# From pair 12 on, couples meet half embeddings of four fields, and two products are added before one sum

### What does this kernel compute?

```python
e = jnp.stack([tbl_f[ids[:, f]] for f in range(32)], axis=1)         # 512 x 32 x 64
row, col = np.triu_indices(32, k=1)                                  # 496 pairs of fields
z = jnp.einsum('bni,oni,bno->bn', e[:, row], kernel, e[:, col])      # kernel: 64 x 496 x 64
h = jnp.concatenate([z, dense_ctx], axis=1)                          # 512 x 512
h = jnp.maximum(h @ W_top1 + b_top1, 0.0)                            # 512 -> 512
h = jnp.maximum(h @ W_top2 + b_top2, 0.0)                            # 512 -> 256
y = h @ W_top3                                                       # 512 x 1
```

### What was edited?

Couples of the pairs 12 to 15 with earlier pairs become "quads": one field of the pair is multiplied by four kernel slices of 64x32 (half of the embedding, fields 4n to 4n+3), and the result meets a tile that holds that half of those four fields. The second half gives a second product, which goes to a ring `half`; GpSimd adds it to the first in place, and one sum with a selector of 32 partitions takes the place of two. There are 52 quad couples in 13 groups of four; each group has two additions of 128x1024 and one sum. The number of couples stays 128. The half tiles are built in `e_quad` by 56 DMAs of 64 KB from SBUF to SBUF, eight for each of seven quads. The ring of kernel slices shrinks from six groups to four. A quad group is summed at least ten couples after its end, a plain one three, in bursts of two groups; what is left is summed after the last couple.

```diff
--- before.py
+++ after.py
+PAIR, INSIDE, QUAD = range(3)
+QUAD_FROM = 12
+QUADS = PAIRS // 2 - 1
+CHUNK_ROWS = 32
 COUPLES = []
-for _q in range(PAIRS):
-    COUPLES += [(_q, _p) for _p in range(_q)]
-    if _q % 2:
-        COUPLES.append((_q, None))
...
+_plain = []
+for _q in range(QUAD_FROM):
+    _plain += [(_q, PAIR, _p, None) for _p in range(_q)] + [(_q, INSIDE, None, None)] * (_q % 2)
+for _i in range(0, len(_plain), 2):
+    _group(_plain[_i:_i + 2], 2)
+for _q in range(QUAD_FROM, PAIRS, 2):
+    _quads = [(_k, _n) for _k in (_q, _q + 1) for _n in range(_q // 2)]
+    _rest = [(_q + 1, PAIR, _q, None), (_q + 1, INSIDE, None, None)]
+    for _i in range(0, len(_quads), 2):
+        _group([(_k, QUAD, _n, _half) for _half in range(2) for _k, _n in _quads[_i:_i + 2]], 4)
+        if _rest and _rows % CHUNK_ROWS == CHUNK_ROWS - 2:
+            _group(_rest, 2)
+            _rest = []
+    if _rest:
+        _group(_rest, 2)
 NC = len(COUPLES)
-COUPLES_THROUGH = [sum(c[0] <= q for c in COUPLES) for q in range(PAIRS)]
...
+SEL_W, SEL4_W = 62, 60
...
+P_RING, H_RING = 12, 6
+def ends(g):
+    return GROUPS[g][0] + (4 if GROUPS[g][1] else 2)
+def second_half(k):
+    return COUPLES[k][1] == QUAD and COUPLES[k][3] == 1
+def home(k):
+    g = GROUP_OF[k]
+    if second_half(k):
+        return (2 * QUAD_GROUPS.index(g) + (k - GROUPS[g][0]) % 2) % H_RING
+    return (2 * g + (k - GROUPS[g][0]) % 2) % P_RING
...
+LAG, QUAD_LAG, BURST = 3, 10, 2
+BURST_AFTER = {}
+_next = 0
+for _k in range(NC):
+    _ready = _next
+    while _ready < NG and ends(_ready) + (QUAD_LAG if GROUPS[_ready][1] else LAG) <= _k + 1:
+        _ready += 1
+    _ready = min([_ready] + [g for g in range(_next + 1, NG) if GROUPS[g][2] != GROUPS[_next][2]])
+    if _ready - _next >= BURST or _ready > _next and GROUPS[_ready - 1][3] + (
+            4 if GROUPS[_ready - 1][1] else 2) == CHUNK_ROWS:
+        BURST_AFTER[_k] = range(_next, _ready)
+        _next = _ready
+LAST_GROUPS = range(_next, NG)
...
 WEIGHTS_AT = 10
...
         idx = sb("idx", [P, 2 * GATHERED * NB], I32)
-        const = sb("const", [P, P + SEL_W])
-        identity, selector = const[:, 0:P], const[:, P:P + SEL_W]
+        const = sb("const", [P, P + SEL_W + SEL4_W])
+        identity = const[:, 0:P]
+        selector, selector4 = const[:, P:P + SEL_W], const[:, P + SEL_W:]
         row_numbers = sb("row_numbers", [TABLE_P, ROW_CHUNKS])
         rows = sb("rows", [P, GATHERED, NB, 2 * EMBED])
         e_pair = sb("e_pair", [P, PAIRS, BATCH])
         k_sb = sb("k_sb", [P, K_RING * K_GROUP, P])
...
+        half = sb("half", [P, H_RING, 2 * BATCH])
...
+        table = half[0:TABLE_P, 0:ONEHOTS // 2].rearrange("p r (n k e) -> p (r n) k e", n=2, k=ROW_CHUNKS)
+        e_quad = sb("e_quad", [P, OH_RING, BATCH])
+        onehot = e_quad[0:TABLE_P]
...
+            def build_quad(n):
+                sp.wait_ge(e_done, max(2 * n + 2, ONEHOT_AT[-1] + 1))
+                for i in range(4):
+                    for h in range(2):
+                        rows_in = slice(64 * (i % 2) + 32 * h, 64 * (i % 2) + 32 * h + 32)
+                        sp.dma_start(e_quad[32 * i:32 * i + 32, 2 * n + h, :],
+                                     e_pair[rows_in, 2 * n + i // 2, :]).then_inc(quad_built[n], 16)
+            built = 0
             for g in range(K_GROUPS):
+                while g >= K_RING and built < QUADS and FIRST_OF[2 * built + 1] <= K_GROUP * (g - K_RING + 1):
+                    build_quad(built)
+                    built += 1
                 if g < K_EARLY:
...
+            for g in QUAD_GROUPS:
+                for i in range(2):
+                    first = GROUPS[g][0] + i
+                    to, of = prod[:, home(first), :], half[:, home(first + 2), :]
+                    pool.wait_ge(prod_done, first + 3)
+                    nc.gpsimd.tensor_tensor(to, to, of, ALU.add).then_inc(added, 1)
...
+            quads = 0
+            for k in range(NC):
+                q, kind, n, h = COUPLES[k]
+                g = GROUP_OF[k]
+                within = k - GROUPS[g][0]
+                if k == 0 or k == FIRST_OF[q]:
                     dve.wait_ge(e_done, q + 1)
-                if c >= P_RING:
-                    dve.wait_ge(summed, ((c - P_RING) // BURST + 1) * 2 * BURST // STRIPS)
-                dve.wait_ge(t_done, c + 1)
-                if p is not None:
-                    meets = e_pair[:, p:p + 1, :].broadcast_to([P, 2, BATCH])
+                if kind == QUAD and n >= quads:
+                    dve.wait_ge(quad_built[n], 8 * 16)
+                    quads = n + 1
+                if within == 0 and g >= P_RING // 2:
+                    dve.wait_ge(summed, g - P_RING // 2 + 1)
+                if within == 2 and QUAD_GROUPS.index(g) >= H_RING // 2:
+                    wait_for_addition(dve, QUAD_GROUPS.index(g) - H_RING // 2)
+                dve.wait_ge(t_done, k + 1)
+                if kind == QUAD:
+                    meets = e_quad[:, 2 * n + h:2 * n + h + 1, :].broadcast_to([P, 2, BATCH])
+                elif kind == PAIR:
+                    meets = e_pair[:, n:n + 1, :].broadcast_to([P, 2, BATCH])
                 else:
                     meets = e_pair[:, q - 1:q + 1, :]
+                ring = half if second_half(k) else prod
                 nc.vector.tensor_tensor(
-                    prod[:, c % P_RING].rearrange("p (n b) -> p n b", n=2), t_ps[:, c % T_RING], meets,
+                    ring[:, home(k)].rearrange("p (n b) -> p n b", n=2), t_ps[:, k % T_RING], meets,
                     ALU.mult).then_inc(prod_done, 1)
...
-            def sum_up(first):
-                chunk, within = divmod(first, CHUNK)
-                r = within // STRIPS
+            def sum_up(g):
+                first, quads, chunk, row = GROUPS[g]
+                if quads:
+                    select, width = selector4[:, SEL4_W - 32 - row:SEL4_W - row], 4
+                else:
+                    select, width = selector[:, SEL_W - 32 - row:SEL_W - row], 2
                 for s in range(STRIPS):
-                    slot, bank = (first + s) // 2 % P_RING, (first + s) % 2
+                    slot, bank = home(first + s // 2), s % 2
                     last = nc.tensor.matmul(
-                        z_ps[32 * s:32 * s + 32, :], selector[:, SEL_W - 32 - 2 * r:SEL_W - 2 * r],
-                        prod[:, slot, bank * BATCH:(bank + 1) * BATCH], start=(within == 0),
-                        stop=(within == CHUNK - STRIPS))
+                        z_ps[32 * s:32 * s + 32, :], select, prod[:, slot, bank * BATCH:(bank + 1) * BATCH],
+                        start=(row == 0), stop=(row + width == CHUNK_ROWS))
                 last.then_inc(summed, 1)
-            def burst(begin, end):
-                chunk = 2 * begin // CHUNK
-                if chunk and 2 * begin % CHUNK == 0:
-                    pe.wait_ge(z_done, chunk)
-                pe.wait_ge(prod_done, end)
-                for first in range(2 * begin, 2 * end, STRIPS):
-                    sum_up(first)
+            def burst(groups):
+                for g in groups:
+                    _, quads, chunk, row = GROUPS[g]
+                    if row == 0 and chunk:
+                        pe.wait_ge(z_done, chunk)
+                    if quads:
+                        wait_for_addition(pe, QUAD_GROUPS.index(g))
+                    else:
+                        pe.wait_ge(prod_done, ends(g))
+                    sum_up(g)
...
-                if k - LAG + 1 >= BURST and (k - LAG + 1) % BURST == 0:
-                    burst(k - LAG + 1 - BURST, k - LAG + 1)
+                burst(BURST_AFTER.get(k, ()))
...
-            half_burst = NC - BURST // 2
-            burst(NC - BURST, half_burst)
...
-            burst(half_burst, NC)
+            burst(LAST_GROUPS)
...
```

More of the change, by code:

```diff
@@ L37, with _group @@
     FIELD_AT[2 * _q:2 * _q + 2] = GATHERED_FIELDS[2 * _i:2 * _i + 2]
+PAIR, INSIDE, QUAD = range(3)
+QUAD_FROM = 12
+QUADS = PAIRS // 2 - 1
+CHUNK_ROWS = 32
 COUPLES = []
-for _q in range(PAIRS):
-    COUPLES += [(_q, _p) for _p in range(_q)]
-    if _q % 2:
-        COUPLES.append((_q, None))
+GROUPS = []
+_rows = 0
+def _group(couples, rows):
+    global _rows
+    GROUPS.append((len(COUPLES), rows == 4, _rows // CHUNK_ROWS, _rows % CHUNK_ROWS))
+    COUPLES.extend(couples)
+    _rows += rows
@@ L48 @@
 NC = len(COUPLES)
-COUPLES_THROUGH = [sum(c[0] <= q for c in COUPLES) for q in range(PAIRS)]
-BLOCKS = 2 * NC
+NG = len(GROUPS)
+FIRST_OF = [min((k for k, c in enumerate(COUPLES) if c[0] == q), default=0) for q in range(PAIRS)]
+QUAD_GROUPS = [g for g in range(NG) if GROUPS[g][1]]
+GROUP_OF = [max(g for g in range(NG) if GROUPS[g][0] <= k) for k in range(NC)]
 STRIPS = 4
[L53 to L59, removed]
-T_RING = 3
-P_RING = 12
+CHUNKS = _rows // CHUNK_ROWS
@@ L63 @@
+LAST_GROUPS = range(_next, NG)
+assert all(k < GROUPS[g + P_RING // 2][0] for k, b in BURST_AFTER.items() for g in b if g + P_RING // 2 < NG)
```

(96 more changed lines are left out.)

### What did one profiled run look like?

One profiled execution on the slowest core, in us unless ns is written; L12 is line 12 of the kernel. 1 busy time (PEld: TensorE's weight loads), 2 busy tenths in 40 slices (PEclk: granted clock), 3 DMA queues, 4 the chain that ended last, 5 costly groups with the idle time before them and its releaser, 6 DMA issues.

```text
span 248.8 us, 3030 instructions
## 1 busy us (share of the span) xinstructions
PE 240.4 (97%) x1242; PEld 83.1 (33%) x1242; DVE 172.4 (69%) x182; ACT 18.6 (7%) x31; POOL 105.5 (42%) x108
## 2 busy tenths in 40 slices
PE   7699999888989999999999999999999999999996
PEld 3223332333333333333333333333333333333341
DVE  2899348767767787778788688788778788850021
ACT  2400010000000010000001000000000000000111
POOL 4897777777777777777777300000000000000000
PEclk9999999999999999999999999999999999999999
DMA  2798311414141416741413212000000000000000
GB/s 54 186 269 239 121 26 28 111 30 111 26 111 29 111 26 196 250 110 26 114 27 110 42 63 82 2 3 0 0 3 0 0 0 3 0 0 0 3 0 0
DMA packets 7878, 15.62 MB, mean 63 GB/s; under 512 B 2750, under 2 KB 3006, under 8 KB 7737
## 3 DMA queue, kind: packets, MB, share of 16 engines
q1 hardware_dynamic: 4536, 12.02, 15.9%
q0 software_dynamic: 3328, 3.41, 7.4%
HBM read 15.42 MB, written 0.00 MB: 62 GB/s over the span
## 4 chain that ended last, share of the span: by engine, by line
PE 94%; DMA 3%; ACT 1%; SPq 0%; issue 0%
PE t_ps L363 48%; PE z_ps L323 24%; PE tr_ps L312 6%; PE t_ps L379 4%; PE tr_ps L301 3%; PE t_ps L409 3%; PE z_ps L312 3%; DMA const<-consts 3%; PE tr_ps L379 2%; ACT e_pair L227 1%; DMA idx<-ids 1%; PE z_ps L416 1%; PE tr_ps L383 0%; SPq L184 0%; PE z_ps L301 0%
## 5 line engine op out<-in xcount | busy, mean ns | idle before, releaser
L283 DVE TENSOR_TENSOR prod<-t_ps,e_pair 128x1024 f32<-128x1024 f32 x128 | 148.7, 1218 | 46.0 <-PE t_ps L363 45.2
L363 PE MATMUL t_ps<-e_pair,k_sb 64*128 64x512 f32 x512 | 122.3, 608 | 2.8 <-ACT e_pair L227 2.7
L211 POOL DMA_INDIRECT rows<-table,idx x104 | 105.3, 1012 | 33.9 <-issue 31.4
L363 PEld LDWEIGHTS t_ps<-e_pair,k_sb 64*128 64x128 f32 x512 | 44.9, 186 | 73.5 <-DVE prod L283 38.4
L323 PE MATMUL z_ps<-prod,const 128*32 128x512 f32 x512 | 61.8, 599 | 0.0
L323 PEld LDWEIGHTS z_ps<-prod,const 128*32 128x32 f32 x512 | 13.3, 109 | 42.4 <-issue 23.4
L260 DVE TENSOR_SCALAR onehot<-prod,row_numbers 125x512 f32<-125x512 f32 x48 | 20.0, 489 | 3.3 <-ACT prod L220 3.2
L227 ACT COPY e_pair<-tr_ps 128x512 f32<-128x512 f32 x14 | 8.2, 585 | 138.3 <-PE tr_ps L301 121.7
L312 PE MATMUL tr_ps<-onehot,table 125*64 125x512 f32 x64 | 16.1, 663 | 2.1 <-DMA const<-consts 2.1
L289 DVE TENSOR_SCALAR rows<-t_ps,b_sb 128x512 f32<-128x512 f32 x2 | 1.5, 750 | 15.3 <-PE t_ps L379 15.3
L379 PE MATMUL t_ps<-z_sb,w_sb 128*128 128x512 f32 x24 | 10.9, 597 | 0.0
(11 more groups left out here) (27 smaller groups left out, 25.5 us busy)
## 6 DMA issues: line engine op xcount, KB each, us to landing
k_sb<-kernel_t SPq DMA_DIRECT2D x16, 512.0 KB, 3.9
rows<-table,idx POOLq DMA_INDIRECT x104, 2.5
table<-table SPq DMA_DIRECT2D x6, 250.0 KB
w_sb<-w SPq DMA_DIRECT2D x1, 1024.0 KB
w_sb<-w SPq DMA_DIRECT2D x1, 512.0 KB
dense_sb<-dense_t SPq DMA_DIRECT2D x1, 256.0 KB
const<-consts SPq DMA_DIRECT2D x1, 95.0 KB, 6.7
wd_sb<-wd SPq DMA_DIRECT2D x1, 64.0 KB
```

The source lines that it names most:

```text
L211: nc.gpsimd.indirect_dma_start(out=rows[:, i // 2, t, EMBED * (i % 2):EMBED * (i % 2 + 1)], out_offset=None, in_=tables[f], in_offset=bass ...
L283: nc.vector.tensor_tensor(prod[:, c % P_RING].rearrange("p (n b) -> p n b", n=2), t_ps[:, c % T_RING], meets, ALU.mult).then_inc(prod_done, 1)
L363: last = nc.tensor.matmul(t_ps[:, k % T_RING, bank, :], k_sb[half, k % (K_RING * K_GROUP), :], e_pair[half, pair, :], start=True, stop=True)
```

### How long did it take before?

| what | before |
|---|---|
| median of 3 runs | 250.71 us (250.35 to 255.49) |
| profiled execution, own time | 250.65 us |
| its span in the profile | 248.8 us |
| TensorE (PE) busy | 240.4 us, 97% |
| VectorE (DVE) busy | 172.4 us, 69% |
| GpSimd (POOL) busy | 105.5 us, 42% |
| ScalarE (ACT) busy | 18.6 us, 7% |
| chain that ended last | PE 94%, DMA 3%, ACT 1% |

### What happened to the run time?

The edit saved 3.3% of the run time.

The kernel after takes 242.35 us (median of 4 runs, 241.95 to 242.64) against 250.84 us before (250.35 to 255.49). The ratio is 0.9667, 95% interval 0.9644 to 0.9689: faster by 3.3%, 8.5 us between the medians. The span of the profiled execution went from 248.8 to 240.1 us.

The account below looks back on a forecast made before the run. TensorE was taken to bound the kernel, the pace passing to VectorE: 12.0 us of sums gone, less 3.5 us and 1 us of waits, leaves about 7.5 us, 250.7 - 7.5 = 243.2 us; 240 to 250 in eight of ten cases.

Parts of the forecast that it names:

- TensorE sets the pace: Before the t_ps and sum matmuls: TensorE has no idle time, VectorE waits for it; four couples take 5.49 us.
- VectorE's products and TensorE's t_ps matmuls stay: All 128 couples are kept; per four couples, 3.64 us of t_ps matmuls and 4.62 us of products remain.
- the gain is 13 sums: On TensorE: 13 of the 64 sums go, at 0.92 us each, 12.0 us, all on the path.
- The waits for VectorE: TensorE waiting for VectorE gives back part of the 12.0 us: 3.5 us early, perhaps another 1 us.
- the first 14 quad couples: No quad sums to do there, so TensorE waits for VectorE 0.25 us a couple, 3.5 us together.
- 1 us later: Small waits where TensorE and VectorE are nearly equal may cost another 1 us.
- The 4.62 us: VectorE's need for the four products of four couples, just above TensorE's 4.56 us.
- the larger of two sums of work: Four quad couples: TensorE needs 4.56 us, VectorE 4.62, so the pace passes to VectorE.
- additions of up to 2.3 us keep pace: On GpSimd: 26 additions, two for each 4.62 us, keep pace up to 2.3 us each; estimated 2.25 us.
- some drift is hidden: The lag of ten couples before quad sums hides some microseconds of drift in GpSimd's additions.
- The forecast's rival: GpSimd additions take 3.1 us each, 13 groups go at 6.2 us, about 260 us; slower by over 2%: 0.10.
- The extra DMAs and the shorter ring of kernel slices: Half-tile DMAs and the shorter ring should stay hidden, as DMA is nearly idle after 160 us.

### Why was the prediction right, and where its steps missed?

The forecast was 243.2 us, 240 to 250, and faster by over 2% with 0.68; measured were 242.35 us and 3.3%.

**The main cause: 13 of 64 sums gone from TensorE.** The forecast said that TensorE sets the pace, that VectorE's products and TensorE's t_ps matmuls stay, and that the gain is 13 sums. This holds. When both halves of each quad group were summed by TensorE again, at the old distance and in the old bursts, with the half tiles, their DMAs, the new order and the shorter ring left in place, the kernel took 250.9 us against 250.85 before. So the whole gain of 8.5 us hangs on those sums and the bursts that went with them, and the rest of the change neither won nor cost anything that these runs can tell.

**The gain on TensorE was forecast too small.** The forecast took 0.92 us for a sum, 12.0 us in all. A sum is 0.86 us, 13 of them 11.2 us. But each burst of sums costs 0.13 us besides, and each unbroken stretch of t_ps matmuls 0.21 us. As quad groups are summed every eight couples and not every four, the last 53 couples have 7 bursts in place of 15 and 9 stretches in place of 16: 1.0 + 1.5 = 2.5 us more, 13.7 us together. With VectorE's quad products halved, so that TensorE hardly waited, the profile from the first of these couples to the end took 89.3 us against 102.9 before, 13.6 us less.

**The waits for VectorE were forecast too small, and put in the wrong place.** The forecast expected TensorE to wait 3.5 us in the first 14 quad couples, where there are no quad sums to do, and 1 us later, as four couples would need 4.56 us of TensorE and 4.62 of VectorE. Halving VectorE's products took 6.1 us off the kernel (5.8 us in this part of the profile), so the waits were about 6 us and not 4.5. Set stretch against stretch, the 15 couples ahead of the first quad sum took 15.96 us where they took 13.86 with the halved products, 2.1 us of wait; nearly 4 us lie later.

Two steps failed. The 4.62 us run from the start of the first product to the end of the fourth; the starts are 1.13 us apart, so VectorE needs 4.53 us for four. And the larger of two sums of work is not the pace: four quad couples took 4.98 us, more than VectorE's 4.53 and more than TensorE's own 4.46 (half of the 8.92 us that eight took with the halved products). When TensorE turned to two sums, VectorE had two couples left, 2.35 us of products, but TensorE needed 1.85 us for the sums and 1.24 us more until the next product could start. So VectorE sat idle for 0.8 to 0.9 us, and later in the stretch TensorE had filled the three slots of t_ps and went at VectorE's 1.13 us a couple. With the same work, but one sum after every four couples, four couples took 4.63 us, all of it TensorE's own work, and the kernel 239.87 us, 2.5 us less, in spite of five more bursts. That the later waits are due to the long bursts, and not to the mean pace of VectorE, is shown by this run. In its profile the same part is 3.0 us longer than with the halved products (92.3 against 89.3 us); five bursts are 1.7 us of this, and the 1.3 us of waits that are left lie almost wholly before 167 us, in the first quad couples. How a shorter lag of the first sums would change them was not tried.

**Both errors nearly cancel.** The gain on TensorE was 1.7 us too small and the waits were about 1.3 us too small, so that the forecast came within 0.9 us of the measured time is in part luck. In the two profiled executions 13.6 us less 5.8 us is 7.8 us, and the part ahead of these couples was 0.9 us shorter too, which makes the 8.7 us of span. Of this, 0.6 us was there at 33 us already, where the six profiled executions (before, after and four variants of it) differ by 1.3 us among themselves, so that part is put down to scatter of the start; the other 0.3 us is left open.

**GpSimd was priced well.** The forecast said that additions of up to 2.3 us keep pace and that some drift is hidden. They took 2.37 us, and since the pace is 4.98 us for two of them, they fit. Without them the kernel took 242.35 us as well. With one sum at a time, where four couples take 4.63 us, they are at the limit: eight in a row took 18.63 us without a pause, 4.66 us for two. No sum waited for them there. The Trainium skill, GPSIMD Engine Reference, "Performance versus the Vector engine", has 4497 ns for an add of 2048 f32; half of that, 2.25 us, was the estimate. The trace has 5% more: 2.37 us for 1024 and 1.27 us for 512 elements, which makes 2.14 ns an element and about 0.18 us for each instruction. VectorE's products took 1.22 us with and without additions running beside them. The Trainium skill, SBUF — State Buffer, "Who interferes with whom", states that a VectorE instruction with at most one SBUF input, outside the two-port performance modes, does not contend with GpSimd; the products read t_ps in PSUM and one SBUF tile, and these runs agree.

**The forecast's rival did not come up.** It needed additions of 3.1 us. The extra DMAs and the shorter ring of kernel slices stayed hidden, as the 250.9 us with them in place show.

### What carries over to other kernels?

When a change takes work from the bounding engine down to about the level of its partner, the pace can be longer than either engine's own work. Take the longest stretch in which the producer does something else and the time until its next result can be used, and compare both with the work that the consumer still has in the ring: here 1.85 + 1.24 us against 2.35 us. With bursts of 0.99 us the sum is 2.23 us, and the waits behind them went; spreading the sums won 2.5 us. An idle engine can take over even slow work, here two additions of 2.37 us for one sum of 0.86 us, as long as its own pace stays below the loop's and its results are wanted late enough. What a partner engine costs is found by halving its work and leaving the rest: the 6.1 us that came off here did not show as idle time of TensorE, because waits between its matmuls were counted as busy.

### What did the runs show of the hardware?

Changing between the t_ps matmuls (64 rows, two side by side) and the sums (128 rows, 32 columns, four side by side) costs TensorE about 0.34 us for each burst, there and back. The Trainium skill, TensorEngine Tiling (Array Packing), "Key Properties", states that a change of tiling mode drains TensorE; the 0.34 us are in keeping with that, but no run here separates the drain from other costs of the change. Two f32 matmuls side by side took 0.857 us, and four sums side by side 0.86 us, so a sum costs the same as a couple's two t_ps matmuls.
